# Two attention-and-experts layers on one core: stack loads moved into the projection, the pads' wait moved, row loads moved into the experts, combines rewritten

## The chip, the cores and the metric

The kernel runs on one core of a Trainium2 chip. The metric is the device time of one execution in microseconds (us); a row of the trace gives durations in us or, as a mean, in ns.

## The reference, cut to what matters

The input x has 2 batches of 2048 tokens with 256 features (float32). Each of two layers computes

```
xn = layernorm(x)
s  = attention(xn)            # 16 heads of 16, causal; layer 1 adds biases and rotary positions
g  = silu(experts(xn))
x  = x + s * g
```

Layer 0's experts are a top-1 mixture of 8 (256 to 1024 to 256, ReLU). With a = sigmoid of the token's best affinity and y = xn + ffn(xn), the result is a * y + (1 - a) * xn. Layer 1's experts are a top-2 mixture of 8 (SwiGLU, bfloat16 weights) whose two results are weighted with w0 and w1, rounded to bfloat16 and added to xn rounded to bfloat16.

## The kernel before, in words

The phases follow each other, each closed by a barrier of all engines (`end_phase`): for layer 0 `norm_project`, `route`, `attention`, `experts0`, `combine`; for layer 1 `norm_project`, `scores_of_layer1`, `route`, `attention`, `experts1`, `combine`. Inside a phase every engine has its own instruction list, and semaphores order them.

**Projection** (`norm_project`). The 4096 tokens go through in 8 chunks of 512; chunks 0 to 3 are batch 0, chunks 4 to 7 batch 1. TensorE multiplies four blocks per chunk into q and k, ScalarE, VectorE and GpSimd split each into three bfloat16 parts (GpSimd writes the last, L415), and SyncE stores them to DRAM (L278, L276), with v (L285) and the normalised rows xn (L290). The parts live in 3 buffers (layer 0) or 4 (layer 1): ScalarE's first part of block n (`highest`, L457) waits until the store of block n-3 or n-4 has landed. In layer 0 VectorE normalises the chunk a second time in place (L329), for which it waits until the chunk's xn store has landed.

**Stacks** (`load_stacks`, L1675). Attention works in 8 units, 4 head groups by 2 batches. The q and k rows of a unit are loaded as "stacks": 24 DMAs of 128 KB each, each into 16 partitions; the values of a unit are one DMA of 512 KB (`load_values`, L1662). `load_first_units` issues stacks 0, values 0, stacks 1, values 1 on SyncE's queue: 50 DMAs, in `route` of layer 0 and in `scores_of_layer1` of layer 1, so that the phase does not end before SyncE has issued them. The stacks of layer 0 lie in the memory of the expert weights w2, those of layer 1 in tensors of their own.

**Routing** (`route`) is a chain of VectorE instructions with two TensorE products.

**Attention.** GpSimd first writes constants: the rows of ones in kY (L1788, 4 memsets) and the padding of va (L1789, L1790). TensorE's list begins with `pe.wait_ge(pad_ok, 8)`, the wait for all eight. Then comes the plan "first": for unit 0, score pieces are multiplied (L1879, L1883) and VectorE takes their row maxima (L1990); GpSimd splits the maxima (L1842, L1844), TensorE transposes them (`lift`, L1893), and SyncE puts them into qY (L1762). Only the products of the plans after it (L1906) and the value products (L1924) read what the memsets write. Ahead of its first part of the plan GpSimd also copies the values of units 0 and 1 (L1800), each after its load has landed.

**experts1.** SyncE loads the biases b1h (1 MB), the first two pairs of slots, w2 and b2h; GpSimd writes `row` and then has one instruction per pair of slots (L1083). The 36 pairs run in a pipeline; SyncE loads a pair of slots two pairs ahead.

**Combine.** 16 pairs of token tiles. GpSimd gathers each tile's expert result rows with an indirect DMA (L1351; one per tile in layer 0, two in layer 1: ya and yb), four pairs ahead. SyncE loads x and xn (L1327, L1329) four pairs ahead and stores r (L1334). VectorE mixes (layer 0: L1378 to L1383; layer 1: L1390 to L1398) and finishes (L1406 or L1412, L1408, L1415). ScalarE stages the attention output (L1444), copies (L1451) and applies SiLU (L1454). All engines but GpSimd run a loop over 12 of the pairs and then 4 written out.

Of the kernel before, what the change touches and what calls it, by code (L numbers as in the profile page):

```python
# [36 lines left out]
P = 128  # L37
# [136 lines left out]
def norm_project(core, T, L, x_dram, w_dram, X):  # L174
# [6 lines left out]
    with ExitStack() as st:  # L181
# [64 lines left out]
        with nc.Block() as block:  # L246
            @block.sync
            def _(sp):
# [39 lines left out]
                for c in range(NCK):  # L288
                    sp.wait_ge(xn_ready, CT * (c + 1))
# [280 lines left out]
def scores_of_layer1(core, T):  # L570
# [5 lines left out]
    with ExitStack() as st:  # L576
# [22 lines left out]
        with nc.Block() as block:  # L599
            @block.sync  # L600
            def _(sp):
# [3 lines left out]
                load_first_units(T, sp)  # L605
# [58 lines left out]
def route(core, T, L):  # L664
# [7 lines left out]
    with ExitStack() as st:  # L672
# [29 lines left out]
        with nc.Block() as block:  # L702
            if L == 0:
                @block.sync
                def _(sp):
                    load_first_units(T, sp)
# [280 lines left out]
def experts1(core, T):  # L987
# [5 lines left out]
    with ExitStack() as st:  # L993
# [61 lines left out]
        with nc.Block() as block:  # L1055
# [204 lines left out]
def combine(core, T, L, O, x_dram, w_dram, out_dram):  # L1260
# [5 lines left out]
    with ExitStack() as st:  # L1266
# [7 lines left out]
        x = [sb(f"x{v}", [P, 2, D]) for v in range(RY)]  # L1274
        xn = [sb(f"xn{v}", [P, 2, D]) for v in range(RY)]
        ya = [sb(f"ya{v}", [P, 2, D]) for v in range(RY)]
        yb = [sb(f"yb{v}", [P, 2, D]) for v in range(RY)]
        va2, vb2 = two("va"), two("vb")
# [7 lines left out]
        be = sb("be", [P, NT])  # L1286
# [7 lines left out]
        step = sem("step")  # L1294
        mixed = sem("mixed")
# [12 lines left out]
        def over_pairs(eng, body):  # L1308

            with eng.Fori(0, NPAIR // RY - 1) as j:  # L1310
                for v in range(RY):
                    body(RY * j + v, v, RY)
            for p in range(NPAIR - RY, NPAIR):
                body(p, p % RY, NPAIR - 1 - p)

        with nc.Block() as block:  # L1316
            @block.sync
            def _(sp):
# [12 lines left out]
                def body(p, w4, left):  # L1331
# [3 lines left out]
                    if left >= RY:  # L1335
                        load(p + RY, w4)

                for p in range(RY):
                    load(p, p)
# [17 lines left out]
            def _(dve):  # L1357
# [3 lines left out]
                NSTEP = 3 if L else 2  # L1361

                def mix(p, w4):
                    v = w4 % 2
                    va, vb, hb = va2[v], vb2[v], hb2[v]

                    def then(ins, k):

                        ins.then_inc(step, 1)
                        if k:  # L1370
                            dve.wait_ge(step, NSTEP * p + k)

                    dve.wait_ge(x_in[w4], 32 // RY * (p - w4) + 32)
                    dve.wait_ge(y_in[w4], (L + 1) * (32 // RY * (p - w4) + 32))  # L1374
                    col = lambda t, u: t[:, bass.ds(2 * p + u, 1)]
                    if L == 0:

                        then(dve.tensor_tensor(va[:, :, :], xn[w4][:, :, :], ya[w4][:, :, :], ALU.add), 0)  # L1378
                        dve.tensor_scalar(vb[:, 0, :], xn[w4][:, 0, :], col(be, 0), None, ALU.mult)
                        then(dve.tensor_scalar(vb[:, 1, :], xn[w4][:, 1, :], col(be, 1), None, ALU.mult), 2)  # L1380
                        dve.wait_ge(gated, p + 1)
                        for u in range(2):
                            m = dve.scalar_tensor_tensor(fo[v][:, u, :], va[:, u, :], col(al, u), vb[:, u, :],  # L1383
                                                         ALU.mult, ALU.add)
                        m.then_inc(mixed, 1)
                    else:
                        top = T.top[:, :, :].rearrange("p c t -> p (c t)")
                        w0 = lambda u: top[:, bass.ds(2 * p + u, 1)]
                        w1 = lambda u: top[:, bass.ds(2 * p + u + NT, 1)]
# [3 lines left out]
                        dve.scalar_tensor_tensor(hb[:, 0, 0, :], ya[w4][:, 0, :], w0(0), va[:, 0, :],  # L1393
                                                 ALU.mult, ALU.add)
                        then(dve.scalar_tensor_tensor(hb[:, 0, 1, :], ya[w4][:, 1, :], w0(1), va[:, 1, :],  # L1395
                                                      ALU.mult, ALU.add), 3)
                        dve.wait_ge(gated, p + 1)
                        dve.tensor_tensor(fo[v][:, :, :], hb[:, 0], hb[:, 1], ALU.add).then_inc(mixed, 1)  # L1398
# [34 lines left out]
            def _(act):  # L1433
# [22 lines left out]
                def body(p, w4, left):  # L1456
# [3 lines left out]
                    if left >= 1:  # L1460
                        ahead(p + 1, 1 - v)
# [656 lines left out]
```

## Time and profile before

| | |
|---|---|
| three timed runs | 2913.42, 2925.98, 2929.57 us; median 2925.98 |
| profiled execution | 2917.67 us, span 2916.0 us |
| TensorE, VectorE, ScalarE, GpSimd busy | 85%, 68%, 59%, 22% of the span |
| mean granted TensorE clock | 0.924 |
| bytes moved | 221.81 MB, mean 76 GB/s |

The span runs from the first to the last instruction. "Busy" counts the time in which an engine has an instruction in flight. Releasers in brackets are what ended an engine's idle time. Layer 0's projection runs to about 154 us, its routing to 179, its attention to about 1075, its experts to 1426, its combine to 1494; layer 1's projection ends at 1660, its scores at 1687, its routing at 1712, its attention at 2636, its experts at 2819.

### The profile page before, as it was taken

Reading aid. Unit: us, or ns where it says so; the run is one execution under the profiler, and the core shown is the slowest. Engines: PE = TensorE matmul, PEld = TensorE weight load, DVE = VectorE, ACT = ScalarE, POOL = GpSimd, SP = SyncE. Lnnn points to the kernel's source line nnn. Section 1 sums busy time; section 2 is a strip of 40 time slices with the busy share of each in tenths; the row PEclk is TensorE's granted clock in tenths of the full one; section 3 lists DMA queues with packets and bytes.
Section 4 is the critical chain, followed back from the end, with each engine's and each line's share of the span. In section 5 each row is a group of like instructions: output and inputs, shape, how many; then the busy total and the mean of one; then the engine's idle time right before and its main releaser. Section 6 shows DMA issues by size and latency. Waiting matters only on the chain. (4 is left out here: it accounts for less than half of the span.)

```text
span 2916.0 us, 54276 instructions
## 1 busy us (share of the span) xinstructions
PE 2490.8 (85%) x19320; PEld 1215.1 (42%) x19321; DVE 1980.5 (68%) x3935; ACT 1717.6 (59%) x3736; POOL 652.3 (22%) x837
## 2 busy tenths in 40 slices
PE   6838999999999989999867538889899999996865
PEld 4513333333333326666544313333343343434654
DVE  6647888888887801112477657768788887835867
ACT  2304777777777763333334404667677777785862
POOL 2325111111111210000235425331011111111246
PEclk9957999999999999999988757989999999998997
DMA  6681033232303322111475630033133023002247
GB/s 198 215 126 59 15 39 52 32 96 45 53 9 45 117 82 84 33 32 32 130 242 144 155 71 30 23 59 65 25 45 52 9 45 52 2 2 91 88 131 219
DMA packets 159959, 221.81 MB, mean 76 GB/s; under 512 B 18832, under 2 KB 131344, under 8 KB 159216
## 3 DMA queue, kind: packets, MB, share of 16 engines
q1 hardware_dynamic: 134192, 159.06, 23.7%
q0 software_dynamic: 15744, 50.21, 5.4%
q10 hardware_dynamic: 9792, 9.44, 1.0%
q8 instruction: 147, 2.41, 0.4%
q14 instruction: 84, 0.69, 0.1%
HBM read 134.36 MB, written 83.76 MB: 75 GB/s over the span
## 5 line engine op out<-in xcount | busy, mean ns | idle before, releaser
L1990 DVE TENSOR_REDUCE s_piece<-s_psM 128x1 f32<-128x512 f32 (+3 forms) x2560 | 1381.4, 601 | 329.2 <-PE s_psM L1879 179.0
L1973 ACT ACTIVATE s_pr<-s_psS 128x512 f32<-128x512 f32 (+3 forms) x1280 | 590.0, 542 | 195.1 <-PE s_psS L1906 188.2
L1973 ACT ACTIVATE w<-s_psS 128x512 f32<-128x512 f32 (+3 forms) x1280 | 589.9, 542 | 184.5 <-PE s_psS L1906 178.0
L1906 PE MATMUL s_psS<-w 64*128 64x512 bf16 (+7 forms) x2560 | 446.4, 353 | 17.8 <-DMA w<-s_rows 14.3
L1879 PE MATMUL s_psM<-w 64*128 64x512 bf16 (+3 forms) x1280 | 407.6, 366 | 55.3 <-POOL s_va L1790 36.6
L1879 PE MATMUL s_psM<-s_kX,s_qX 64*128 64x512 bf16 (+3 forms) x1280 | 408.8, 367 | 51.7 <-POOL s_va L1790 32.7
L1906 PE MATMUL s_psS<-s_qX,s_kX 64*128 64x512 bf16 (+3 forms) x1280 | 346.5, 355 | 17.5 <-DMA s_qY<-s_rows 14.0
L1906 PE MATMUL s_psS<-s_qY,s_kY 34*128 34x512 bf16 (+3 forms) x1280 | 348.0, 354 | 0.0
L1924 PE MATMUL s_psV<-s_pr,s_va 128*32 128x512 f32 (+3 forms) x2560 | 305.6, 550 | 19.5 <-POOL s_pr L1815 19.5
L1924 PE MATMUL s_psV<-w,s_va 128*32 128x512 f32 (+3 forms) x2560 | 303.3, 546 | 4.1 <-POOL w L1815 4.1
L1906 PEld LDWEIGHTS s_psS<-w 34*128 34x128 bf16 (+1 forms) x2560 | 174.9, 95 | 226.8 <-ACT w L1973 128.8
L1883 PE MATMUL s_psM<-half_mask,half_id 64*128 64x128 bf16 (+1 forms) x2048 | 253.3, 210 | 0.0
L1883 PEld LDWEIGHTS s_psM<-half_mask,half_id 64*128 64x128 bf16 x2048 | 187.0, 98 | 68.0 <-issue 12.4
L1879 PEld LDWEIGHTS s_psM<-w 64*128 64x128 bf16 x1280 | 108.0, 94 | 213.2 <-DVE s_piece L1990 153.4
L1879 PEld LDWEIGHTS s_psM<-s_kX,s_qX 64*128 64x128 bf16 x1280 | 108.2, 95 | 209.7 <-DVE s_piece L1990 152.3
L926 ACT ACTIVATE e_hT<-e_psG,e_b 128x128 f32<-128x128 f32 x320 | 86.8, 382 | 177.5 <-PE e_psG L959 168.6
L1906 PEld LDWEIGHTS s_psS<-s_qX,s_kX 64*128 64x128 bf16 x1280 | 105.8, 96 | 202.4 <-ACT s_pr L1973 126.5
L883 DVE COPY e_h<-e_psH 128x1024 f32<-128x1024 f32 x41 | 50.2, 1224 | 170.9 <-PE e_psH L950 170.9
L1815 POOL TENSOR_SCALAR_AFFINE_SELECT w<-w 128x512 f32<-128x512 f32 x128 | 81.3, 635 | 372.7 <-ACT w L1973 372.6
L1815 POOL TENSOR_SCALAR_AFFINE_SELECT s_pr<-s_pr 128x512 f32<-128x512 f32 x128 | 81.3, 636 | 364.6 <-ACT s_pr L1973 364.5
L521 PE MATMUL a_psQ<-a_xT,a_w 128*128 128x512 f32 x256 | 135.7, 674 | 21.4 <-ACT a_xT L450 21.4
L1351 POOL DMA_INDIRECT c_ya<-result,pos x64 | 67.1, 1048 | 379.5 <-DVEq L1358 353.5
(196 smaller groups left out, 3180.2 us busy)
## 6 DMA issues: line engine op xcount, KB each, us to landing
w<-qk SPq DMA_DIRECT2D x192, 128.0 KB, 9.1
w<-in_w POOLq DMA_DIRECT2D x16, 1024.0 KB, 15.3
qk<-a_sp SPq DMA_DIRECT2D x32, 384.0 KB, 2.9
qk<-a_sp SPq DMA_DIRECT2D x96, 128.0 KB, 2.4
e_xs<-sorted SPq DMA_DIRECT2D x79, 128.0 KB, 2.0
result<-e_y ACTq DMA_DIRECT2D x36, 256.0 KB, 2.2
v<-a_vs SPq DMA_DIRECT2D x32, 256.0 KB, 2.9
s_raw<-v SPq DMA_DIRECT2D x16, 512.0 KB, 3.3
```

The source lines that it names most:

```text
L521: m = pe.matmul(psQ[n % NQ][:, :], w[:, k, blk * P:blk * P + P], xT[c % 2][:, k, :], start=(k == 0), stop=(k == KD - 1))
L883: dve.tensor_copy(h[:, :], psH[:, :]).then_inc(h_ready, 1)
L926: r = act.activation(hT[:, f * P:f * P + P], psG[:, f * P:f * P + P], ACT.Relu, bias=b1[:, bass.ds(e * FC + f, 1)])
L1351: pool.indirect_dma_start(out=(yb if c else ya)[p % RY][:, u, :], out_offset=None, in_=T.result_dram[L], in_offset=bass.IndirectOffsetOnAx ...
L1815: pool.affine_select(block_, block_, [[0, HG], [1, P]], ALU.is_ge, fill, 0, -1)\
L1879: x = pe.matmul(bank[:, 0:w], qX[par][side, h // 2, i * P:i * P + P], kX[par][side, h // 2, kc * CH:kc * CH + w], start=True, stop=(kc < c))
L1883: x = pe.matmul(bank[:, w - P + 64 * (part ^ h % 2):w], T.half_id[side, part, :], T.half_mask[side, part, 64 * (part ^ h % 2):P], start=False,
L1906: x = pe.matmul(psS[slot % RS][:, a:CH], kk[par][rows_, h // 2, j * P:j * P + P], qq[par][rows_, h // 2, c * CH + a:c * CH + CH], start=op ...
L1924: x = pe.matmul(psV[32 * h:32 * h + 32, a:CH], va[par][:, j, h, :], pr[:, (HG * g + h) % NPB, a:CH], start=(j == 0), stop=(j == CT * c + C ...
L1973: act.activation(pr[:, (HG * g + h) % NPB, a:CH], psS[slot % RS][:, a:CH], ACT.Exp, scale=float(DH) ** -0.5).then_inc(exped, plan.fills_s( ...
L1990: dve.tensor_reduce(piece[c % 2][:, i4, h, kc:kc + 1], psM[slot % RM][:, 0:w], AX.X, ALU.max, negate=True).then_inc(reduced, plan.fills_m( ...
```

## The change

- In the projection SyncE, ahead of chunk 5's stores, waits for the landed stores of batch 0 and issues the 24 stack loads of unit 0. `load_first_units` becomes `load_second_unit`: values 0, stacks 1, values 1 (26 DMAs). The stacks' tensors are allocated ahead of the projection.
- TensorE's wait for the pads stands ahead of its first lift, no longer at the head of its list.
- In layer 1 the rows x1 and xn (8 DMAs of 1 MB on GpSimd's queue, at the head of `experts1`) go into the memory of the attention's stacks; the combine of layer 1 no longer loads x and xn, and all its engines' pairs are written out instead of looped.
- Layer 0's mix becomes xn + al * ya: two instructions for five. In layer 1 the products yb * w1 and the rounded xn move from VectorE to ScalarE (`scale`); VectorE keeps two multiply-adds and one addition.

```diff
                 for c in range(NCK):
+                    if c == NC + 1:
+                        for i in range(NSP):
+                            sp.wait_ge(sp_out[i], SPO * len(range(i, NBLK * NC, NSP)))
+                        load_stacks(T, sp, 0)
                     sp.wait_ge(xn_ready, CT * (c + 1))
...
-def load_first_units(T, sp):
-    load_stacks(T, sp, 0)
+def load_second_unit(T, sp):
     load_values(T, sp, 0)
     load_stacks(T, sp, 1)
     load_values(T, sp, 1)
...
             def _(pe):
                 pe.sem_inc(valued, 4)
-                pe.wait_ge(pad_ok, 8)
...
                         elif kind == "lift":
                             _, _, c = step
+                            if (m, c) == (0, 0):
+                                pe.wait_ge(pad_ok, 8)
                             pe.wait_ge(max_split, NC * m + c + 1)
...
                 pool.memset(row[0:1, :], 1.0).then_inc(row_ok, 1)
+                for i in range(NT // 8):
+                    for dram, buf in ((T.x1_dram, T.rows_x[i]), (T.xn_dram, T.rows_n[i])):
+                        pool.dma_start(buf, dram.rearrange("(t p) d -> p t d", p=P)[:, 8 * i:8 * i + 8, :])\
+                            .then_inc(T.rows_in[i], 16)
...
                     if L == 0:
-                        then(dve.tensor_tensor(va[:, :, :], xn[w4][:, :, :], ya[w4][:, :, :], ALU.add), 0)
-                        dve.tensor_scalar(vb[:, 0, :], xn[w4][:, 0, :], col(be, 0), None, ALU.mult)
-                        then(dve.tensor_scalar(vb[:, 1, :], xn[w4][:, 1, :], col(be, 1), None, ALU.mult), 2)
                         dve.wait_ge(gated, p + 1)
                         for u in range(2):
-                            m = dve.scalar_tensor_tensor(fo[v][:, u, :], va[:, u, :], col(al, u), vb[:, u, :],
+                            m = dve.scalar_tensor_tensor(fo[v][:, u, :], ya[w4][:, u, :], col(al, u), xn_at(p, w4)[:, u, :],
                                                          ALU.mult, ALU.add)
                         m.then_inc(mixed, 1)
                     else:
-                        dve.tensor_scalar(va[:, 0, :], yb[w4][:, 0, :], w1(0), None, ALU.mult)
-                        then(dve.tensor_scalar(va[:, 1, :], yb[w4][:, 1, :], w1(1), None, ALU.mult), 0)
-                        then(dve.tensor_scalar(hb[:, 1], xn[w4][:, :, :], 0.0, None, ALU.add), 2)
...
+                        dve.wait_ge(scaled, p + 1)
+                        for u in range(2):
+                            m = dve.scalar_tensor_tensor(hb2[v][:, 0, u, :], ya[w4][:, u, :], col(T.top[:, 0, :], u),
+                                                         va2[v][:, u, :], ALU.mult, ALU.add)
...
+                def scale(p, w4):
+                    v = w4 % 2
+                    wait_x(act, p, w4)
+                    act.wait_ge(y_in[w4], 64 // RY * (p - w4) + 64)
+                    act.wait_ge(mixed, p + RY - 1)
+                    for u in range(2):
+                        act.activation(va2[v][:, u, :], yb[w4][:, u, :], ACT.Copy,
+                                       scale=T.top[:, 1, :][:, bass.ds(2 * p + u, 1)])
+                    act.copy(hb2[v][:, 1], xn_at(p, w4)).then_inc(scaled, 1)
...
                     if left >= 1:
                         ahead(p + 1, 1 - v)
+                    if left >= 2 and L:
+                        scale(p + 2, (w4 + 2) % RY)
```

## Rows read from the trace of the kernel before

**Rows 1.** Windows: busy us (instructions) of PE, PEld, DVE, ACT, POOL; clock, DMA share, GB/s.
```profile
154.50:179.30 24.80, 2.08 (x4) 1.17 (x4) 10.88 (x39) 0.00 (x0) 0.00 (x0) 0.50 1.00 126
1427.00:1494.00 67.00, 43.81 (x192) 33.55 (x192) 53.23 (x113) 28.59 (x52) 34.41 (x32) 0.88 0.81 255
```
**Rows 2.** Timeline, layer 0's routing into attention: start, duration, engine, line, operation, idle before.
```profile
168.62 0.17 DVE L769 COPY top<-t_mx 128x32 f32<-128x32 f32 x1
179.36 7.07 POOL L1788 MEMSET w<- 2x4096 bf16 x2 [31.32 <-POOLq L116]
...
196.17 0.29 PE L1879 MATMUL s_psM<-w 64*128 64x128 bf16 x1 [36.64 <-POOL s_va L1790]
...
208.82 1.04 POOL L1800 COPY s_va<-s_raw 128x1024 f32<-128x1024 f32 x1 [11.61 <-DMA s_raw<-v]
...
219.80 0.59 PE L1893 MATMUL s_psS<-idb,s_nmp 128*8 128x128 bf16 x4
```
**Rows 3.** Timeline of SyncE's queue in layer 0's routing: first and last of 50 DMAs.
```profile
154.72 11.07 SPq L1675 DMA_DIRECT2D w<-qk  x24
...
177.49 0.42 SPq L1662 DMA_DIRECT2D s_raw<-v  x1
```
**Rows 4.** Timeline, layer 1's scores and the head of its attention.
```profile
1680.96 0.29 DVE L626 CAST aff<-r_lg 128x256 f32<-128x256 bf16 x1
...
1685.95 0.42 SPq L1662 DMA_DIRECT2D s_raw<-v  x1
...
1712.35 7.07 POOL L1788 MEMSET s_kY<- 2x4096 bf16 x2 [56.98 <-POOLq L116]
...
1729.16 0.28 PE L1879 MATMUL s_psM<-s_kX,s_qX 64*128 64x128 bf16 x1 [32.69 <-POOL s_va L1790]
```
**Rows 5.** DMA queues, 1661 to 1701: packets, MB, share of 16 engines.
```profile
q1 hardware_dynamic: 3152, 7.48, 94.4%
```
**Rows 6.** Timeline of the projections, layer 0's chunk 5 and layer 1's chunks 5 and 6.
```profile
105.11 0.80 SPq L290 DMA_DIRECT2D xn<-w  x1
...
120.25 2.47 DVE L329 TENSOR_SCALAR w<-w,a_mean,a_rstd 128x256 f32<-128x256 f32 x4
...
1611.09 0.59 SPq L290 DMA_DIRECT2D xn<-X  x1
...
1626.44 0.62 ACT L457 CAST a_sp<-a_rest 128x512 bf16<-128x512 f32 x1 [2.49 <-POOL a_rest L425]
```
**Rows 7.** Layer 0's combine: groups by line (busy us, mean ns, idle before), then windows.
```profile
L1383 DVE SCALAR_TENSOR_TENSOR c_fo<-c_va,c_al,c_vb 128x256 f32<-128x256 f32 x32 | 14.1, 481 | 1.9 <-DVE c_vb L1380 0.6
...
L1378 DVE TENSOR_TENSOR c_va<-c_xn,c_ya 128x512 f32<-128x512 f32 x16 | 11.0, 685 | 7.2 <-DMA c_ya<-result,pos 7.2
...
L1379 DVE TENSOR_SCALAR c_vb<-c_xn,c_be 128x256 f32<-128x256 f32 x16 | 5.5, 346 | 0.0
...
L1351 POOL DMA_INDIRECT c_ya<-result,pos x32 | 34.4, 1075 | 361.3 <-DVEq L1358 344.8 <-DVE c_fo L1383 10.8 <-issue 5.8
...
1470.00:1480.00 10.00, 6.83 (x33) 5.05 (x32) 9.42 (x21) 4.45 (x9) 5.51 (x5) 1.00 0.96 300
...
1500.00:1510.00 10.00, 3.24 (x10) 2.36 (x11) 5.26 (x27) 1.58 (x4) 0.00 (x0) 0.50 1.01 344
```
**Rows 8.** Timeline: GpSimd's issue of a 1 MB DMA, and the head of experts1.
```profile
997.19 0.90 POOL L806 DMA_DIRECT2D w<-in_w  x1
...
2641.67 0.58 PE L1198 MATMUL e_psX<-idb,e_xs 128*128 128x128 bf16 x4 [13.45 <-DMA e_xs<-sorted]
...
2650.66 1.15 POOL L1083 TENSOR_TENSOR e_parts<-e_r,e_parts 128x512 bf16<-128x512 f32 x1 [13.81 <-ACT e_parts L1135]
```
**Rows 9.** Layer 1's combine: two groups by line, and one instruction of the timeline.
```profile
L1351 POOL DMA_INDIRECT c_ya<-result,pos x32 | 32.7, 1021 | 18.2 <-issue 9.4 <-DVEq L1358 8.7
...
L1444 ACT ACTIVATE c_os<-O 128x512 f32 x12 | 7.4, 613 | 0.0
...
2906.37 0.35 DVE L1390 TENSOR_SCALAR c_va<-c_yb,top 128x256 f32<-128x256 f32 x1
```

More of the change, by code:

```diff
@@ L1273, in combine @@
         RY = 4
-        x = [sb(f"x{v}", [P, 2, D]) for v in range(RY)]
-        xn = [sb(f"xn{v}", [P, 2, D]) for v in range(RY)]
+        if L:
+            of_pair = lambda rows, p: rows[p // 4][:, 2 * (p % 4):2 * (p % 4) + 2, :]
+            x_at = lambda p, w4: of_pair(T.rows_x, p)
+            xn_at = lambda p, w4: of_pair(T.rows_n, p)
+            wait_x = lambda eng, p, w4: eng.wait_ge(T.rows_in[p // 4], 32)
+        else:
+            x = [sb(f"x{v}", [P, 2, D]) for v in range(RY)]
+            xn = [sb(f"xn{v}", [P, 2, D]) for v in range(RY)]
+            x_at = lambda p, w4: x[w4][:, :, :]
+            xn_at = lambda p, w4: xn[w4][:, :, :]
+            wait_x = lambda eng, p, w4: eng.wait_ge(x_in[w4], 32 // RY * (p - w4) + 32)
         ya = [sb(f"ya{v}", [P, 2, D]) for v in range(RY)]
         yb = [sb(f"yb{v}", [P, 2, D]) for v in range(RY)]
-        va2, vb2 = two("va"), two("vb")
+        va2 = two("va")
         hb2 = [sb(f"hb{v}", [P, 2, 2, D], BF16) for v in range(2)]
@@ L1308, in over_pairs @@
         def over_pairs(eng, body):
[L1310 to L1313, printed above, removed]
+            if L == 0:
+                with eng.Fori(0, NPAIR // RY - 1) as j:
+                    for v in range(RY):
+                        body(RY * j + v, v, RY)
+            for p in range(0 if L else NPAIR - RY, NPAIR):
                 body(p, p % RY, NPAIR - 1 - p)
@@ L1334, in body @@
                     sp.dma_start(pair(out_dram, p), r[v][:, :, :]).then_inc(out[v], 16)
-                    if left >= RY:
+                    if left >= RY and L == 0:
                         load(p + RY, w4)
-                for p in range(RY):
+                for p in range(0 if L else RY):
                     load(p, p)
@@ L1360, in _ @@
                 dve.sem_inc(added, RY)
-                NSTEP = 3 if L else 2
                 def mix(p, w4):
                     v = w4 % 2
[L1365 to L1373, printed above, removed]
+                    wait_x(dve, p, w4)
                     dve.wait_ge(y_in[w4], (L + 1) * (32 // RY * (p - w4) + 32))
@@ L1646, in open_stacks @@
     sb = lambda n, s, d=F32: core.sb(f"s{L}_{n}", s, d, stack)
-    T.raw = [sb(f"raw{u}", [P, TS, GW]) for u in range(2)]
     if L:
@@ L1657, in open_stacks, with open_values @@
     T.stack_in = [core.sem(f"s{L}_stack_in{u}") for u in range(2)]
+def open_values(core, T, L, stack):
+    T.raw = [core.sb(f"s{L}_raw{u}", [P, TS, GW], F32, stack) for u in range(2)]
 def load_values(T, sp, m):
@@ L2031, in build @@
         T.m1_in = core.sem("m1_in")
+        T.rows_in = [core.sem(f"rows_in{i}") for i in range(NT // 8)]
         T.cleared = [core.sem("cleared0"), core.sem("cleared1")]
@@ L2062, in build @@
             attention(core, T, 1, O)
+            as_rows = lambda t: t[:, :, :].rearrange("p b t -> p (b t)").bitcast(F32).rearrange("p (t d) -> p t d", d=D)
+            T.rows_x = [as_rows(t) for t in T.qX + T.kX]
+            T.rows_n = [as_rows(t) for t in T.qY + T.kY]
             experts1(core, T)
```

33 lines of the change are left out of this document (16 added, 17 removed).

## The prediction

> **What bounds the kernel now.** I read the page's slices first: TensorE is nearly always busy in both attentions, whose inner work the change does not touch, and low between them. So I went to the windows and timelines of the stretches between. From 154.5 to 179.3 VectorE works 10.9 us, GpSimd and ScalarE nothing, and the DMA engines are full at only 126 GB/s [rows 1]. VectorE's routing ends at 168.8, but SyncE's queue issues its last of 50 DMAs at 177.5, and GpSimd starts the attention only at 179.36 [rows 2, 3]: the phase ends with SyncE's issue. Then GpSimd writes pads, and TensorE's first product starts at 196.17, released by the last pad. The first lift comes at 219.80, 23.6 us of maxima later [rows 2]. Layer 1 repeats it: VectorE done at 1681.25, SyncE at 1686.37; pads from 1712.35; first product at 1729.16 [rows 4]. Layer 0's combine is VectorE's (53.2 busy us of 67, DMA engines 0.81) [rows 1]; layer 1's is GpSimd's 64 gathers, one behind the other, whose idle time before them is their own issue but for the phase's start [rows 9].
>
> **Part 1, the pads' wait.** Nothing in the maxima reads a pad. TensorE can start where GpSimd starts its pads: 196.17 - 179.36 = 16.8 us in layer 0 and 1729.16 - 1712.35 = 16.8 in layer 1 [rows 2, 4]. Cover: the pads take 16.8 us and stand under 23.6 us of maxima, so the lift does not wait for them; the margin is 6.8 us. Ahead of the lift GpSimd also has to copy the values of units 0 and 1, the second of which waited for its load until 208.82 [rows 2]. That load ended a queue of 7.3 MB (50 DMAs) and was issued at 177.49 [rows 3]; now the queue is 4.2 MB, issued in 12 us instead of 23. At 126 GB/s 4.2 MB take 33 us from the phase's start, the lift comes 15.3 + 23.6 = 39 us after it: hidden by about 5 us. Gain: 33.6.
>
> The memsets would now run beside VectorE's maxima. The trace has GpSimd's value copy (1.04 us) beside them at 208.82 and it is not longer than others [rows 2], so I charge nothing. The Trainium skill (SBUF — State Buffer, the two sides of SBUF) speaks of a port pair that GpSimd and some VectorE instructions lock against each other; if every memset locked VectorE out, the 16.8 us would come back whole. No row shows that for maxima that read PSUM.
>
> **Part 2, unit 0's stacks leave the routing.** 24 of 50 DMAs go: 11.07 us of issue [rows 3]. Layer 0: SyncE ends at 154.7 + 12.1 = 166.8, so VectorE's 168.8 is last; the phase ends 1 us later, near 170, instead of 179.4: 9.3 us gained, less than the 11.1 removed. Layer 1: SyncE ends at 1674.8 and VectorE's 1681.25 is last: 5.1 us gained [rows 4]. Gain: 14.4.
>
> **Part 3, the same DMAs inside the projection.** They are not free there. In layer 0 they are issued at 105.1 [rows 6], ahead of chunk 5's xn store, which starts 11.1 us later and stands behind 3.1 MB in the same queue. Nothing shows these loads mixed with stores, so I bound them: at the 126 GB/s of [rows 1] they take 25 us, at layer 1's rate (7.48 MB in 40 us, 187 GB/s [rows 5]) 17 us, plus 3 for what is queued. VectorE's second normalisation of chunk 5, at 120.25 [rows 6], waits for that store: it would land at 105.1 + 25 + 3 + 1 = 134, so 13.5 us late (5 at the high rate, 25 if nothing were hidden, 0 if the stores did not wait behind the loads). ScalarE's fourth block of the chunk waits for the first store in the same way. I take 13.5, because the destination and the rows are those of [rows 1]. In layer 1 the loads go in at 1611.1 and the first wait on a late store is ScalarE's at 1626.44 [rows 6], for a block stored four blocks before: at 187 GB/s the loads are through at 1629, the xn store and the block land by 1633, so 6.5 us late (0 to 18). Cost: 20.
>
> The rule of the Trainium skill (DMA: Bandwidth & Descriptors, queues and rings) that descriptors of one ring are consumed in order speaks against the change here; by it the stores do stand behind the loads, as I have counted. It also says that completion need not be in order; then the 0 would be nearer.
>
> **Part 4, layer 0's combine.** VectorE loses one instruction of 0.685 us and two of 0.346 per pair; with dispatch the period goes from 3.54 (53.2 busy us / 16 pairs = 3.33, and VectorE is 94% busy in the middle) to about 2.3 [rows 1, 7]. Next is GpSimd: two gathers of 1.08 plus a gap of 0.3, 2.75 per pair. But the DMA engines are at 0.96 with 300 GB/s in this stretch already [rows 7], 1.05 MB per pair. Their best near it is 344 GB/s at 1.01 [rows 7], which is 3.05 us per pair. So between 0.96 x 3.54 = 3.4 and 3.05: 0.14 to 0.49 for 12 pairs, 2 to 6 us, and the two mixes left when the last load has landed are 1.2 us shorter each. I take 5.5; bounds 2 and, if GpSimd set the pace, 13.
>
> **Part 5, experts1.** GpSimd issues 8 DMAs of 1 MB at 0.90 each: 7.2 us, from 2636.9 to 2644, while its first own work starts at 2650.66 [rows 8]. SyncE's queue is not touched. But 8.4 MB now share the DMA engines with b1h, the first slots, w2 and b2h. TensorE's start at 2641.67 waited for slots [rows 8]; with half the engines for a queue, 1.3 MB land about 3 us later. Later slot loads have two pairs of lead. Cost 3; bounds 0 and 10.
>
> **Part 6, layer 1's combine.** The gathers' issue stays: 64 at 1.0 plus 0.3. Their mean is 1.02 here and 1.08 in layer 0's combine [rows 7, 9], so what runs beside a gather moves it by some 0.05: 64 of them, 3 us. VectorE's removed instructions and 8.4 MB fewer beside them may give back up to that; I take 2. At the end ScalarE's two scalings and copy (about 0.35 + 0.35 + 0.6, from 0.61 for 512 columns [rows 9]) stand before VectorE's mix of the last pair, which was three instructions from 2906.37: 1.3 against 1.1, so 0.3 lost. Writing the pairs out: no price shown; 0, at most 2 either way. Gain 1.7.
>
> **Sum.** 33.6 + 14.4 - 20 + 5.5 - 3 + 1.7 = 32.2. Against the profiled execution of 2917.67 this gives 2885.5. That execution lies 8.3 below the median of the three runs; the four together average 2921.7. I forecast for a median and so go 4 up: 2890.
>
> **The rivals.**
> A. The forecast, one dead stretch half given back in the projection: 0.55, 2890.
> B. The loads are hidden in the projection (stores land between them, DMA engines have room there): the 20 is 0; 2870. For it: DMA engines are partly idle in the projection. Against: a full queue at 126 GB/s. 0.20.
> C. They are hidden not at all: 25 and 17 lost, and with the rest 10 gained: 2912, within what can't be told from no change. 0.09.
> D. The slower side: loads and stores mixed run slower than loads alone. The place is chunk 5 in either layer; the price is the transfer's length, and the change is a loss from 52 us in both projections together, 26 each, which is 3.1 MB at 120 GB/s with nothing hidden. At half of 126 GB/s it would be 50 each: 2966. Against: layer 0's combine mixes loads and stores at 255 GB/s [rows 1]. 0.04.
> E. The change does not do what it says for the pads: unit 1's values land late (the queue still drains the projection's stores), GpSimd's copy waits, and with it the split and the lift. 12 us lost: 2902. The margin is 5 us. 0.07.
> F. Layer 0's combine goes down to GpSimd's pace: 8 more gained: 2882. 0.05.
>
> **How the numbers follow.** A, B, E and F are gains of over 0.5%, about 14.6 us and about what a measurement can tell: 0.87. C is within it, 0.09. D is slower, 0.04. The range takes in A to F without C and D, with 4 us at either side for the spread of the runs: 2864 to 2910.
>
> **What would show it.** In the profile after: route of layer 0 ends with VectorE, about 15 us from its start; TensorE's first L1879 within 1 us of GpSimd's first memset in both layers; the first lift 23.5 us after, not released by GpSimd. In the projections VectorE's L329 of chunk 5 idle on a DMA for some 13 us, ScalarE's L457 in layer 1 for 6. Layer 0's combine: DMA share near 1, VectorE idle on c_xn or c_ya. Layer 1's: the same chain of gathers. A projection that is not longer makes A wrong and B right; a lift released by a load or by GpSimd makes part 1 wrong.

## The result, and where the time went

| | before | changed |
|---|---|---|
| timed runs | 20, 2913.42 to 2930.13 us | 20, 2906.48 to 2919.45 us |
| median | 2926.26 us | 2911.2 us |
| span of the profiled execution | 2916.0 us | 2910.4 us |
| mean granted clock | 0.924 | 0.926 |

The ratio of the changed kernel to the one before is 0.9961, 95% interval 0.9951 to 0.9971. The gain is real, 15 us in the medians, 0.39 to 0.51% by ratio or median, and less than half of the 36 us forecast; 2911.2 lies just above the range's upper end. The profile of before is of an execution 8 us below its median and that of after is at its median, so the spans of the two profiles differ by only 5.6 us. That difference is split below at landmarks that both traces have: the first instruction of a phase on the engine that starts it. In the last two columns plus is time lost.

| stretch | before | after | difference | forecast |
|---|---|---|---|---|
| layer 0 projection, to routing's first instruction | 154.76 | 172.61 | +17.85 | +13.5 |
| layer 0 routing, to the first pad | 24.60 | 15.36 | -9.2 | -9.3 |
| layer 0 attention, to the expert weights' issue | 896.58 | 880.85 | -15.7 | -16.8 |
| layer 0 experts, to the first gather | 351.18 | 353.28 | +2.1 | 0 |
| layer 0 combine, to layer 1's first load | 67.73 | 61.11 | -6.6 | -5.5 |
| layer 1 projection, to the scores | 165.53 | 182.09 | +16.6 | +6.5 |
| layer 1 scores and routing | 51.97 | 47.78 | -4.2 | -5.1 |
| layer 1 attention, to experts1's first load | 924.04 | 910.11 | -13.9 | -16.8 |
| experts1, to the first gather | 183.72 | 190.77 | +7.05 | +3 |
| layer 1 combine, to the end of the span | 95.89 | 96.44 | +0.6 | -1.7 |

One row missed by 10 us, the projection of layer 1; with layer 0's projection, experts1 and the small rows it adds up to the 27 us that the profiled sum lacks. The gains came near their forecasts. Taken at the places that the change touches (part 1 from the first pad to the first lift, not over the whole attention), the trace gives 33.1 + 13.4 - 34.4 + 6.6 - 7.1 - 0.6 = 11 us, and the ratio gives 11.4.

**The gains.** The timeline of the changed kernel at the head of both attentions (start, duration, engine, line, operation, idle before; the rows answer to [rows 2, 4]):

```profile
187.97 7.07 POOL L1807 MEMSET w<- 2x4096 bf16 x2 [21.73 <-POOLq L116]
188.22 0.26 PE L1897 MATMUL s_psM<-w 64*128 64x128 bf16 x1 [10.85 <-DVEq L2000]
...
204.78 2.01 POOL L1819 COPY s_va<-s_raw 128x1024 f32<-128x1024 f32 x2
...
211.84 0.59 PE L1913 MATMUL s_psS<-idb,s_nmp 128*8 128x128 bf16 x4
...
1713.34 0.26 PE L1897 MATMUL s_psM<-s_kX,s_qX 64*128 64x128 bf16 x1 [16.16 <-DVEq L2000]
...
1736.97 0.59 PE L1913 MATMUL s_psS<-idb,s_nmp 128*8 128x128 bf16 x4
```

TensorE starts 0.25 us after the first pad (1713.08 in layer 1), the lift comes 23.6 us after TensorE's first product in both layers, and from the first pad to the lift it is 23.9 us where it was 40.4. The value copies wait for nothing. In layer 0 SyncE's queue ends at 184.6 and VectorE's routing at 186.7: VectorE is last, as forecast.

**The loss in the projections.** The 24 stack loads, issued back to back, are called the lump here. The timeline of the changed kernel, SyncE's queue (SPq), ScalarE and VectorE in chunk 5 of layer 0, then of layer 1 ([rows 6] has the same places before):

```profile
104.02 1.95 SPq L1695 DMA_DIRECT2D w<-qk  x2
...
117.89 0.39 SPq L295 DMA_DIRECT2D xn<-w  x1
118.33 0.50 SPq L278 DMA_DIRECT2D qk<-a_sp  x1
...
133.56 0.58 ACT L462 CAST a_sp<-a_psQ 128x512 bf16<-128x512 f32 x1 [19.72 <-DMA qk<-a_sp]
...
134.17 0.69 DVE L360 TENSOR_TENSOR a_rest<-a_psQ,a_sp 128x512 f32<-128x512 f32 x1 [18.22 <-ACT a_sp L462]
...
1599.61 3.73 SPq L1695 DMA_DIRECT2D s_qX<-qk  x8
...
1611.30 1.82 SPq L276 DMA_DIRECT2D qk<-a_sp  x3
1613.16 0.59 SPq L285 DMA_DIRECT2D v<-a_vs  x1
...
1626.90 0.62 ACT L462 CAST a_sp<-a_rest 128x512 bf16<-128x512 f32 x1 [15.83 <-DMA qk<-a_sp]
...
1627.59 0.69 DVE L371 TENSOR_TENSOR a_vs<-a_psV,a_bv 128x512 f32<-128x512 f32 x1 [17.71 <-DMA v<-a_vs]
```

ScalarE's same two instructions in the timeline of the kernel before:

```profile
118.25 0.58 ACT L457 CAST a_sp<-a_psQ 128x512 bf16<-128x512 f32 x1 [3.27 <-PE a_psQ L521]
...
1622.81 0.62 ACT L457 CAST a_sp<-a_rest 128x512 bf16<-128x512 f32 x1
```

The store that ScalarE needs for its fourth block of layer 0's chunk 5 was issued at 118.33, right behind the lump of loads, and released ScalarE at 133.56, 29.5 us after the lump's first load. In the kernel before the same instruction started at 118.25, released by TensorE. VectorE, GpSimd and TensorE stop with it. In layer 1 ScalarE stops at 1611 and VectorE at 1610, for a q or k store and a v store issued behind the lump, and go on 27.3 us after its start.

The windows of the changed kernel, columns as in [rows 1]: while the lump passes, the DMA engines are full at 134 to 156 GB/s, and when TensorE comes back its clock is down:

```profile
110.00:120.00 10.00, 8.34 (x32) 6.02 (x33) 3.56 (x9) 3.37 (x8) 2.27 (x2) 0.83 1.06 144
120.00:130.00 10.00, 5.60 (x18) 2.90 (x16) 0.00 (x0) 0.00 (x0) 0.00 (x0) 0.93 1.05 156
130.00:140.00 10.00, 0.43 (x2) 0.44 (x3) 5.72 (x14) 2.21 (x4) 3.18 (x3) 0.50 0.76 248
140.00:150.00 10.00, 8.43 (x25) 5.65 (x24) 4.93 (x15) 3.55 (x8) 2.30 (x2) 0.55 0.68 230
...
1610.00:1620.00 10.00, 4.84 (x16) 2.61 (x14) 0.00 (x0) 1.07 (x6) 1.01 (x1) 1.00 1.05 134
1620.00:1630.00 10.00, 0.00 (x0) 0.00 (x0) 2.41 (x4) 1.14 (x2) 1.47 (x2) 0.51 1.04 264
```

Two windows of the kernel before, then ScalarE's next fourth block, one chunk later, in the timeline of the changed kernel:

```profile
130.00:140.00 10.00, 10.00 (x40) 6.16 (x39) 6.12 (x11) 3.41 (x6) 3.74 (x5) 1.00 0.82 266
140.00:150.00 10.00, 5.31 (x29) 4.03 (x27) 4.82 (x9) 2.83 (x5) 5.19 (x5) 0.86 0.79 260
```

```profile
149.75 0.58 ACT L462 CAST a_sp<-a_psQ 128x512 bf16<-128x512 f32 x1 [4.48 <-PE a_psQ L526]
```

Before, the granted clock in 130 to 140 was 1.00; now it is 0.50 there, the 1.2 GHz level: TensorE, which had waited since the middle of the window before, is busy 0.43 us in this one, and it is still at 0.55 in the next, where it has work again. Of the 17.85 us that layer 0's projection lost, 15.3 are there when the stalled block starts (133.56 for 118.25). The other 2.5 come in the next chunk, where ScalarE waits for TensorE: from fourth block to fourth block it took 16.2 us, and 13.5 before.

**experts1 and the combines.** The timeline of the changed kernel at the head of experts1 (before: [rows 8]), then its groups by line, VectorE's mix in layer 0's combine, with a window of that combine, and the gathers in layer 1's (columns: busy us, mean ns, idle before):

```profile
2623.73 0.95 POOL L1087 DMA_DIRECT2D s_qX<-x  x1
...
2629.16 0.58 PE L1207 MATMUL e_psX<-idb,e_xs 128*128 128x128 bf16 x4 [14.13 <-DMA e_xs<-sorted]
...
2647.40 0.61 PE L1207 MATMUL e_psX<-idb,e_xs 128*128 128x128 bf16 x4 [5.96 <-DMA e_xs<-sorted]
```

```profile
L1389 DVE SCALAR_TENSOR_TENSOR c_fo<-c_ya,c_al,c_xn 128x256 f32<-128x256 f32 x32 | 14.1, 481 | 24.4 <-DMA c_ya<-result,pos 13.7 <-DMA c_xn<-xn 10.7
...
1445.00:1455.00 10.00, 7.08 (x36) 5.35 (x35) 7.19 (x14) 4.88 (x9) 5.89 (x7) 1.00 1.03 331
...
L1370 POOL DMA_INDIRECT c_yb<-result,pos x32 | 32.9, 1028 | 9.8 <-issue 9.8
L1370 POOL DMA_INDIRECT c_ya<-result,pos x32 | 31.3, 979 | 18.2 <-issue 8.8 <-DVEq L1377 8.7 <-DVE c_fo L1400 0.6
```

The wait at 2647.40, for the third pair of slots, is new: their load stands behind w2 and b2h, and these share the engines with 8.4 MB of rows. Counted from the phase's first load, TensorE starts on the first slots 0.7 us later than before (5.97 us against 5.28) and on the third pair 6.9 us later. In layer 0's combine VectorE now waits 24.4 us for gathers and xn rows while the DMA engines are full at 331 GB/s in the middle of it: they bound this combine, as forecast. In layer 1's the 64 gathers have the same busy time as before (64.2 against 64.3 us), so its removed loads and instructions together gave nothing.

### The profile page after: what moved, and what is told of

Same layout as the page of the kernel before. It is cut to its first block and busy times, and to the rows that moved or that the text cites. A ratio compares the mean times of both kernels' runs of the same rounds, so it can differ in the third digit from the quotient of the medians.

```text
span 2910.4 us, 53937 instructions
## 1 busy us (share of the span) xinstructions
PE 2490.9 (86%) x19320; PEld 1215.5 (42%) x19321; DVE 1947.4 (67%) x3838; ACT 1739.3 (60%) x3784; POOL 656.5 (23%) x845
## 5 line engine op out<-in xcount | busy, mean ns | idle before, releaser
L1897 PE MATMUL s_psM<-s_kX,s_qX 64*128 64x512 bf16 (+3 forms) x1280 | 408.8, 367 | 34.7 <-DVEq L2000 16.2
L1897 PE MATMUL s_psM<-w 64*128 64x512 bf16 (+3 forms) x1280 | 406.7, 365 | 29.9 <-DVE s_piece L2010 15.3
L1926 PEld LDWEIGHTS s_psS<-s_qX,s_kX 64*128 64x128 bf16 x1280 | 105.6, 95 | 205.5 <-ACT s_pr L1993 125.7
L974 PE MATMUL e_psY<-w,e_hT 128*128 x640 | 149.6, 387 | 2.6 <-issue 1.7
## 6 DMA issues: line engine op xcount, KB each, us to landing
w<-in_w POOLq DMA_DIRECT2D x16, 1024.0 KB, 15.3
```

What stands on the lines that cost most here:

```text
L974: m = pe.matmul(psY[:, 0:D], hT[:, f * P:f * P + P], w2f[:, bass.ds(e * (FC * D) + f * D, D)], start=(f == 0), stop=(f == FC - 1))
L1897: x = pe.matmul(bank[:, 0:w], qX[par][side, h // 2, i * P:i * P + P], kX[par][side, h // 2, kc * CH:kc * CH + w], start=True, stop=(kc < c))
L1926: x = pe.matmul(psS[slot % RS][:, a:CH], kk[par][rows_, h // 2, j * P:j * P + P], qq[par][rows_, h // 2, c * CH + a:c * CH + CH], start=op ...
```

## The experiments

All ratios are to the kernel before, run beside each kernel, whose median moved between 2918.6 and 2926.3 from set to set; so kernels of different sets are compared by their ratios and by stretches of the profiles. 0.0034 of the ratio is 10 us.

### The loads back in the routing queue

```diff
-                    if c == NC + 1:
...
-                        load_stacks(T, sp, 0)
...
 def load_second_unit(T, sp):
+    load_stacks(T, sp, 0)
     load_values(T, sp, 0)
```

> The changed kernel with unit 0's 24 stack loads back at the head of the routing queue (layer 0's routing, layer 1's scores); everything else of the change kept. Theory: in the changed kernel these loads cost 17.9 us in layer 0's projection and 16.6 in layer 1's, and bring back 9.3 and 4.2 of routing. Without them layer 1 gains 12.4. In layer 0 the projection gains 17.9 and the routing loses 9.3, but unit 1's values again end a queue of 50 loads and land near 209, so GpSimd's split and the first lift come near 210 and not at 203: net 1.5. Sum: 14 below the changed kernel, near 2897. Rival one (my forecast's sizes: 20 lost, 14 gained): 6 below, near 2905. Rival two (the values do not hold the lift): 21 below, near 2890.

Measured: 2890.0 us, ratio 0.9894 (0.9872 to 0.9917), 20 us better than the changed kernel's 0.9961. Layer 1's projection took 165.2 us, before's length, and routing's first instruction came at 156.06 in layer 0. Parts 2 and 3 of the change together lose some 20 us, where I had forecast 6. The size is near the second rival's 21 and not the theory's 14. Yet the timeline of GpSimd, of this kernel, shows that the values do wait; they hold the lift by 2.0 us (25.9 from the first pad, against 23.9), less than I had counted:

```profile
180.63 7.07 POOL L1803 MEMSET w<- 2x4096 bf16 x2 [31.29 <-POOLq L116]
...
204.89 1.04 POOL L1815 COPY s_va<-s_raw 128x1024 f32<-128x1024 f32 x1 [6.40 <-DMA s_raw<-v]
205.87 0.21 POOL L1857 CAST s_nmp<-s_nm 128x16 bf16<-128x16 f32 x1
```

### The pads' wait alone

```diff
                 pe.sem_inc(valued, 4)
-                pe.wait_ge(pad_ok, 8)
...
                             _, _, c = step
+                            if (m, c) == (0, 0):
+                                pe.wait_ge(pad_ok, 8)
                             pe.wait_ge(max_split, NC * m + c + 1)
```

> The kernel before with the pads' wait moved to the first lift and nothing else. The forecast's part 1 gave 33.6 us (16.8 per layer). Theory now: layer 1 gains 14 to 16; in layer 0 the first lift waits for GpSimd, whose copy of unit 1's values waits for a load that lands near 209, so it gains 9.5 only. Together about 24: 2902 against 2926 for the kernel before. Rival: the full 33.6, 2893.

Measured: 2896.9 us (2879.67 to 2916.18), ratio 0.9902 (0.9876 to 0.9927), 26 to 29 us; the interval allows 21 to 36, so it excludes neither. The stretches decide. From first pad to first lift (40.44 before) it is 28.8 us in layer 0, a gain of 11.6, and 23.9 in layer 1, a gain of 16.5: 28 together. The value copy waited 9.37 us for its load, until 205.5. The profiled execution is the slowest of the six, at a granted clock of 0.884, but its maxima in layer 1 take the same 23.6 us as elsewhere. Alone, part 1 is worth less than 33.6, because in layer 0 it leans on part 2, which empties the queue ahead of the values. It is still worth more than the whole change.

### The same loads, spread

```diff
+                    def early(k):
+                        if c > NC:
+                            n = 8 * (c - NC - 1) + 2 * k
+                            load_stacks(T, sp, 0, (n, n + 1))
...
                     store_parts(c, 0)
+                    early(0)
                     store_v(c, 0)
                     store_parts(c, 1)
+                    early(1)
                     store_parts(c, 2)
+                    early(2)
                     store_v(c, 1)
                     store_parts(c, 3)
+                    early(3)
```

> The changed kernel with the same 24 loads spread over the last three chunks of the projection, two behind each store of a q or k block. Theory (the order in the queue: one lump of 24 holds the next stores up for 23 us, and ScalarE and VectorE wait for these stores): each store now waits behind two loads, some 2 us, most of which its three buffers cover, so the two projections give back most of the 34.5 us, and the kernel lies 20 to 28 below the changed one: 2883 to 2891. Rival (the transfer time itself is what is paid, wherever it lies, since the DMA engines have no room): 0 to 5 below, 2906 to 2911.

Measured: 2876.6 us, ratio 0.9845 (0.9824 to 0.9865), 34 us better than the changed kernel, more than the 20 to 28 expected. Layer 1's projection took 165.7 us (before 165.53, changed 182.09), and layer 0's routing began at 161.43 (154.76 and 172.61): 27.6 us in the two projections, in the theory's band. Most of the rest lies in the two attentions, 4.2 and 3.2 us shorter, which the edit does not touch. The engines carry the same bytes through the same queue in the same phase; only their place is new. ScalarE's waits for stores in layer 0 are now short; its timeline, the first and the longest of six:

```profile
130.56 0.59 ACT L469 CAST a_sp<-a_psQ 128x512 bf16<-128x512 f32 x1 [1.01 <-DMA qk<-a_sp]
...
145.33 0.59 ACT L469 CAST a_sp<-a_psQ 128x512 bf16<-128x512 f32 x1 [3.66 <-DMA qk<-a_sp]
```

And the windows, columns as above: the DMA engines run at 286 to 315 GB/s where the lump had them full at 144 to 156.

```profile
130.00:140.00 10.00, 10.00 (x44) 6.79 (x43) 6.10 (x12) 4.39 (x8) 5.14 (x5) 1.00 1.02 286
140.00:150.00 10.00, 7.05 (x33) 4.79 (x31) 2.51 (x5) 3.07 (x6) 2.30 (x2) 0.93 1.05 315
```

So the lump costs mostly by its place and not by its bytes: the rival "transfer time is paid wherever it lies" falls, though some 4 to 7 of layer 0's 17.9 us remain.

### The values ahead of the second unit's stacks

```diff
     load_stacks(T, sp, 0)
     load_values(T, sp, 0)
+    load_values(T, sp, 1)
     load_stacks(T, sp, 1)
-    load_values(T, sp, 1)
```

(against the kernel with the loads back in the routing queue)

> As the kernel with the stacks in the routing queue, with the values of unit 1 ahead of the stacks of unit 1. Theory: GpSimd's copy no longer waits in layer 0, the first lift comes 23.6 us after the first maximum, near 203.5, and the kernel lies 6 to 7 below the one with the values last: near 2890. Rival (the lift waits for something else, the stacks or the split): 0 to 1 below.

Measured: 2886.7 us, ratio 0.9874 (0.985 to 0.9898), 3 us better than with the values last in the same set, within the noise of both. The copy's wait went, and the lift came 23.9 us after the first pad instead of 25.9. But the phase became 2.5 us longer: SyncE needed 13.61 us for the second 24 loads and not 11.15. I had taken before's landing near 209; in both kernels that start TensorE early and load the values last it was 205 (why is open), so there were 2 us to win and not 6, and the longer issue took them. The expected size was missed; that the values hold the lift was right.

### The row loads, late

```diff
-                for i in range(NT // 8):
-                    for dram, buf in ((T.x1_dram, T.rows_x[i]), (T.xn_dram, T.rows_n[i])):
...
                         .then_inc(split, 1)
+                    if n >= 4 and n % 2 == 0 and n < 20:
+                        row_load(n // 2 - 2)
```

> As the kernel with the stack loads spread over the projection, with the 8 row loads of layer 1's experts issued one at a time behind GpSimd's work of pairs 4, 6, ... 18, and not in a lump at the head. Theory (part 5 of the forecast was too small: the row loads share the DMA engines with w2, b2h and the third slots, and hold TensorE 5 to 6 us on those slots and 5 us at a slower start): experts1 goes from 191 back to 184, and the kernel is 7 faster, near 2870. Rival (the seven us come from something else, or the spread loads hold later slots as much): 0 to 2 faster, near 2876.

Measured: 2869.3 us, ratio 0.9837 (0.9816 to 0.9858); against 0.9845 that can't be told apart by time. The stretch can: experts1 took 185.7 us against 191.8 in the spread kernel, 190.8 in the changed and 183.7 before. TensorE's wait for the third pair of slots, 5.96 us, is not in its timeline:

```profile
2596.63 0.55 PE L1217 MATMUL e_psX<-idb,e_xs 128*128 128x128 bf16 x4
```

### Spread over four chunks

```diff
-                        if c > NC:
-                            n = 8 * (c - NC - 1) + 2 * k
-                            load_stacks(T, sp, 0, (n, n + 1))
+                        if c >= NC:
+                            a = 6 * (c - NC) + (0, 1, 3, 4)[k]
+                            load_stacks(T, sp, 0, range(a, a + (1, 2, 1, 2)[k]))
```

(against the kernel with late row loads; the wait for batch 0's landed stores moves with it, behind the first store of chunk 4)

> As the kernel with the row loads issued late, with the 24 stack loads spread over the last four chunks of the projection, six per chunk. In the spread kernel layer 0's projection is still 6.7 us longer than before, and its DMA engines are full from 130 to 150. Theory: with a third fewer per chunk they fit into the idle share (a third of each 17 us chunk), and 3 to 5 us come back: near 2866. Rival (the 6.7 us are the last chunk's two loads behind the last stores): no change, near 2870.

Measured: 2869.2 us, ratio 0.9838 (0.9816 to 0.9861), the same as with three chunks. Layer 0's routing began at 158.68, against 158.44 in the kernel with late rows and 161.43 in the spread kernel, which have the same projection: 3 us is what two executions differ by, so the 6.7 us that I wanted to explain were 4 to 7. The theory is not borne out.

### The rows loaded in the combine again

```diff
-                for i in range(NT // 8):
...
-        if L:
...
-            x_at = lambda p, w4: of_pair(T.rows_x, p)
...
+        x = [sb(f"x{v}", [P, 2, D]) for v in range(RY)]
...
+        x_at = lambda p, w4: x[w4][:, :, :]
```

> The changed kernel without its row loads: layer 1's combine loads x and xn pair by pair, as the kernel before did; the new forms of the mix stay. Theory: experts1 is 7 us shorter (191 to 184), and the combine is 0 to 3 longer, since GpSimd's 64 gathers set its pace either way and 8.4 MB run beside them: 2911 - 5 = 2906. Rival (the row loads take load off the gathers and win more than they cost, as the forecast's 1.7 against 3 nearly has it): the same or slower, 2911 to 2914.

Measured: 2902.1 us, ratio 0.9947 (0.9927 to 0.9967), 4 us better than the changed kernel by ratio, the intervals overlapping. experts1 took 187.0 us (190.8 in the changed kernel), and the combine 97.8 against 96.4: the move of the rows loses 3.8 and gives back 1.4. Part 5 has the sign of the theory, with half of its size. This combine, with the new forms of the mix and the loads, is also 1.9 us longer than before's 95.9, so the removed loads may be worth something that the new forms or the written-out pairs take back. That is rough: the changed combine itself took 94.6 to 96.5 us in the other profiles.

### The lump on ScalarE's queue

```diff
-                        load_stacks(T, sp, 0)
...
                 for c in range(NCK):
+                    if c == NC + 1:
+                        for i in range(NSP):
+                            act.wait_ge(sp_out[i], SPO * len(range(i, NBLK * NC, NSP)))
+                        load_stacks(T, act, 0)
                     highest(c, 0)
```

> The changed kernel with the same lump of 24 loads, issued by ScalarE on its own queue at the head of its chunk 5, in place of SyncE's. Theory (the order in SyncE's queue is what holds the stores): the stores are no longer behind 3.1 MB, but share the engines with it, and ScalarE itself is held for the 11 us of issue; of the 34.5 us that the two projections lose, 12 to 20 come back: 2891 to 2899. Rival (the engines being full is what costs, whatever the queue): 2907 to 2915.

Measured: 2897.8 us, ratio 0.9932 (0.991 to 0.9954), 8 us better than the changed kernel, less than the 12 expected at least. The stretches: routing in layer 0 from 163.74 (-8.9 against the changed kernel), layer 1's projection 176.9 us (-5.2): 14 of the 34 us, in the band of the theory. What is left is ScalarE's own issue and the sharing of the engines; the run does not tell them apart. ScalarE's timeline in layer 0:

```profile
103.28 13.96 ACTq L1694 DMA_DIRECT2D w<-qk  x20
117.35 0.58 ACT L457 CAST a_sp<-a_psQ 128x512 bf16<-128x512 f32 x1 [15.39 <-issue]
...
127.24 0.58 ACT L457 CAST a_sp<-a_psQ 128x512 bf16<-128x512 f32 x1 [5.77 <-DMA qk<-a_sp]
```

With the loads on another queue the wait for the same block's store is 5.77 us and not 19.72. That is not a clean measure of the order in the queue: ScalarE, held by its 24 issues, produced the block late, and SyncE issued this store at 120.57, 19 us after the lump's first load, when less of the lump was left. The queues' rows say more: from 104 to 114 SyncE's queue moved 1.51 MB while ScalarE's moved 1.09 MB of the lump, so both went forward together.

### Half of the lump

```diff
-                        load_stacks(T, sp, 0)
+                        load_stacks(T, sp, 0, range(0, 12))
...
 def load_second_unit(T, sp):
+    load_stacks(T, sp, 0, range(12, 24))
```

> The changed kernel with half of the lump: 12 of unit 0's 24 stack loads stay ahead of chunk 5's stores, the other 12 go back to the head of the routing queue. Theory (the stores wait until the lump has passed, less a fixed slack that the buffers cover): the lump of 24 passes in 23 us and costs 17 per projection, so the slack is about 6; a lump of 12 passes in 11.5 and costs 5 to 6. Layer 0: projection 12 better than the changed one, routing 3.5 worse (SyncE issues 38 loads, 17.6 us, against VectorE's 14); layer 1: projection 11 better, scores not longer. Together 19 to 20 below the changed kernel, near 2892. Rival (cost in proportion to the bytes, no slack): 8.5 per projection, 17 - 3.5 = 13.5 below.

Measured: 2889.6 us, ratio 0.9887 (0.9872 to 0.9902), 22 us better than the changed kernel; both the theory's 19 to 20 and the rival's 13.5 were too small, the theory's less so, and the stretches named in it give 18.7. The waits (timeline of ScalarE, both layers):

```profile
123.97 0.58 ACT L462 CAST a_sp<-a_psQ 128x512 bf16<-128x512 f32 x1 [9.76 <-DMA qk<-a_sp]
...
1609.09 0.62 ACT L462 CAST a_sp<-a_rest 128x512 bf16<-128x512 f32 x1 [4.30 <-DMA qk<-a_sp]
```

Twelve loads fewer shorten the waits of 19.72 and 15.83 by 10.0 and 11.5 us. In layer 1 half of the lump leaves 4.3 and not 7.9: about 7 us of the lump are covered there. In layer 0 half leaves half, 9.76, of which 3.3 is ScalarE's ordinary wait for TensorE at that place (118.25 in the kernel before). Against the kernel before, the projections are 8.1 and 5.0 us longer.

### The lump behind the xn store

```diff
-                    if c == NC + 1:
...
-                        load_stacks(T, sp, 0)
                     sp.wait_ge(xn_ready, CT * (c + 1))
                     sp.dma_start(xnd[:, CT * c:CT * c + CT, :], X[:, CT * c:CT * c + CT, :])\
                         .then_inc(xn_out[c], 16)
+                    if c == NC + 1:
...
+                        load_stacks(T, sp, 0)
                     store_parts(c, 0)
```

> The changed kernel with the lump one place later, behind chunk 5's xn store and still ahead of its q, k and v stores. The forecast named VectorE's second normalisation, which waits for that xn store, as what is late in layer 0. Theory now: ScalarE's wait for the first q or k store of the chunk comes two instructions earlier and binds, with VectorE's wait for the v store in layer 1; both are still behind the lump, so nothing changes but the issue of one DMA: 0 to 1 below the changed kernel, 2910. Rival (the xn store is the one that binds): layer 0's projection 10 to 13 shorter, 2900.

Measured: 2909.5 us, ratio 0.9952 (0.9935 to 0.997), an interval that holds the changed kernel's 0.9961. Neither projection is shorter (175.1 and 183.1 us). ScalarE waited 21.35 us in layer 0 and 16.59 in layer 1, both for q or k stores. The xn store, on which the forecast's 13.5 us hung, is not what binds.

### Five buffers in layer 0

```diff
-    NSP = 4 if L else 3
+    NSP = 4 if L else 5
```

(on top of the kernel with spread stack loads and late row loads)

> As the kernel with spread stack loads and late row loads, with five buffers in place of three for the three-part blocks of layer 0's projection. Theory: in the spread kernel ScalarE sat idle for its stores for 12.8 us in the last three chunks of layer 0's projection, and the projection was still 3 to 6 us longer than before; two more buffers cover that: 3 to 5 us below, near 2865. Rival (the DMA engines are full there, or the chain from VectorE to GpSimd sets the chunk's period): no change, 2869.

Measured: 2862.0 us (2859.16 to 2874.86), ratio 0.9802 (0.9781 to 0.9823). ScalarE's 10.2 us of waits for stores in layer 0 are gone from its groups of waits, yet routing began at 158.55 against 158.44 with three buffers: the projection is not shorter, as the rival said. The ratio is 0.0035 below that of the kernel with late rows, the intervals overlapping slightly, and no stretch of the profiles that the buffers touch accounts for it. It is the fastest version run, 61 us below the kernel before in its set and 46 us below the changed kernel by ratio; whether the two buffers have a part in that stays open.

## Why the prediction was wrong, step by step

**Part 1** (gain 33.6) held: 16.6 us per layer from first pad to lift. Over the whole attentions it was 29.7, but their length moves by more than the difference: layer 0's, with the same code in it, took 866 to 884 us in the profiles of the changed kernel and its variants. The granted clock is a part of this at most: from about 40 us after the attention's start to its end in layer 0 it was 0.98 or 0.99 in five profiles, the one before among them, and 0.93 in the execution profiled for the pads' wait alone, which took 892 us. The cover of 5 us for unit 1's values was there. The memsets beside VectorE's maxima cost nothing: the lift comes 23.6 us after TensorE's first product with them and without. The port lock of the Trainium skill (SBUF — State Buffer, SBUF: two separate sides), which I weighed against this part, is limited there to VectorE instructions in a two-port mode or with two inputs in SBUF. The maxima read one tensor, in PSUM, and the 23.6 us agree.

**Part 2** (gain 14.4) held: 13.4.

**Part 3** (cost 20), the stack loads inside the projection, is the step that failed: it measured 34.4. The mechanism was right, the two sizes were not, each for a reason of its own.

- Layer 0, 17.9 for 13.5. The passage was right: first store back 29 us after the first load forecast, 29.5 measured. In part that is luck: the windows show 144 to 156 GB/s and not 126, while in the first 6 us 0.66 MB of GpSimd's and earlier stores went beside the lump, more than I had put ahead of it. But I set the passage against VectorE's second normalisation at 120.25, and named ScalarE's fourth block only as waiting "in the same way". That block is at 118.25 before, 2 us earlier, and holds the rest of the chunk; with the lump behind the xn store the wait stayed. Then TensorE, idle for 14 us, came back at 1.2 GHz, and the next chunk took 2.5 us more, a cost that my sum had no term for.
- Layer 1, 16.6 for 6.5. I took 187 GB/s, the mean of a window of 7.48 MB in which values and tables were loaded too [rows 5]; the lump itself ran at 134 to 154, so it let go 27.3 us after its start and not 22. And I took ScalarE's block at 1626.44 for the first that waits, a block stored four before; in the changed kernel it stopped at 1611, in the schedule of before one block earlier, at 1622.81, and VectorE stopped at 1610 for the v store, which I had not looked at. Some five for the time to letting go and four for the place make most of the ten.

Rival B, that the loads are hidden, was right about the room in the DMA engines and wrong about this placement. The spread kernels have it: cost 4 to 7 in layer 0, 0.2 to 1.7 in layer 1. Rival C's time, 2912, is what came out, but by luck: it counted 42 lost where 34 were, and only 3 of the 7 in experts1. D did not happen: stores mixed with loads run faster, 286 to 315 GB/s, than loads alone.

The Trainium skill's rule (DMA: Bandwidth & Descriptors, queues, rings and completion order), that descriptors of a ring are consumed in order, is borne out: a store issued 14.3 us after the lump's first load released its waiter 29.5 us after it; with one pair of loads ahead instead of 24 loads, the waits are 1 to 3.7 us. The same section says that each engine takes the queues in turn; the lump on ScalarE's queue agrees, with 1.51 MB of SyncE's queue and 1.09 MB of the lump moved in the same 10 us.

**Part 4** (gain 5.5) held: 6.6, with VectorE idle for gathers and xn rows.

**Part 5** (cost 3) was too small: 7 in the profile, 4 to 6 by the kernels without the rows or with late rows. I had looked at the first slots alone, which came 0.7 us later. The third pair's load stands behind w2 and b2h and came 6.9 us later; "two pairs of lead" holds only once the pipeline runs.

**Part 6** (gain 1.7): nothing. The gathers' busy time stayed 64 us. The kernel with the rows loaded in the combine again hints at 1.4 for the removed loads, with the new forms taking it back, but executions differ by as much.

Layer 0's experts, which the change does not touch, took 2.1 us more; in the other profiles they lie between 351.1 and 354.5, and at 358.8 in the one at a granted clock of 0.884, so no cause was sought. The four us that I added for the execution's place in its spread were too few: it was 8 below the median. And the range was not the one that its own rule gives: from rival B to rival E with 4 us at either side is 2866 to 2906.

## What to carry to other kernels

Work moved into a phase with idle DMA time is cheap only if it is cut to the size of that idle time: put loads one or two at a time behind the stores of a queue, not as a lump ahead of a store whose buffer is waited for. To cost a lump, take the rate of the same form of transfer, and walk every engine for its first wait on anything issued behind it, v stores and buffer reuse included; the earliest decides. Then ask whether TensorE will idle long enough to come back at half the clock.

## What was not expected of the hardware

- The stack loads (128 KB into 16 partitions each) fill all DMA engines at 134 to 156 GB/s; interleaved two by two with stores, the same engines move 286 to 315 GB/s, at the same share of about 1. While such loads run alone, room is left that other transfers could use here. Why was not tested.
- A stall of the stores cost clock as well: TensorE, busy 5.6 us in 120 to 130 and 0.43 in 130 to 140, was granted 0.55 in 140 to 150, where it was busy 8.4; in the kernel before, without the stall, it had 1.00 and 0.86 in these two windows.
- 24 loads were issued in 11.15 us behind one values load and in 13.61 behind two, and the lump itself took 13.43 us of issue in the projection. Issue time is not only a count of instructions; why it grew was not tested.
